# Second attention: the shift's turn in the last step of a group, keys before the first maxima, the output product in two column halves

## The edit

Four things. The turn "S" moves from step 12 of a group to step 14, its last, behind the turn "A" in step 13. In the opening the first key product moves ahead of the wait for the queries of group 0, so that every later product moves up by one place, and DVE takes the low half of the last group's queries behind the shift instead of between the maxima. The output product goes into two PSUM banks of 256 columns each; all but the last group's part of both is computed before the last output is needed, and DVE adds and takes statistics half by half. The FFN waits for its scales behind these statistics, and PE's filler matmuls ahead of the FFN become 21 instead of 17.

```diff
-            if t == TS + 2 and g + 1 < G:
-                here.append(turn_of("S", g + 1, 0))
             if t == TS + 3 and g:
                 here.append(turn_of("A", g - 1, 0))
+            if t == TS + 4 and g + 1 < G:
+                here.append(turn_of("S", g + 1, 0))
...
-                if k >= 7 and (k - 7) % 3 == 0:
+                if k in (7, 10):
                     queries(1 + (k - 7) // 3)
             shift(0)
+            queries(G - 1)
...
-            dve.wait_ge(s_y, 1)
-            dve.scalar_tensor_tensor(x_sb[:, 0, :], psum[:, 0, :], 1.0 / L.so, x_sb[:, 0, :], ALU.mult,
-                                     ALU.add).then_inc(s_done, 1)
+            for h in range(2):
+                cols = x_sb[:, 0, h * D // 2:(h + 1) * D // 2]
+                dve.wait_ge(s_y, h + 1)
+                dve.scalar_tensor_tensor(cols, psum[:, h, 0:D // 2], 1.0 / L.so, cols, ALU.mult, ALU.add).then_inc(s_done, 1)
+                dve.wait_ge(s_done, h + 1)
+                dve.bn_stats(side.stats[:, h, :], cols).then_inc(side.s_stats, 1)
...
             queries(query_ops[:each])
-            pe.wait_ge(s_qhi, 1)
...
+            keys(key_ops[:per])
+            pe.wait_ge(s_qhi, 1)
             pe.wait_ge(late.s_low, len(late.tiles))
-            spread = L.NKT + len(rest) // per
+            spread = L.NKT - 1 + len(rest) // per
...
-                if k < L.NKT:
-                    keys(key_ops[k * per:(k + 1) * per])
+                if k < L.NKT - 1:
+                    keys(key_ops[(k + 1) * per:(k + 2) * per])
...
-                    ins = pe.matmul(psum[:, 0, :], aT[:, xp, c, :], woT[:, wp, c, :], start=o == 0,
-                                    stop=o == len(ops) - 1)
+                    ins = pe.matmul(psum[:, h, 0:D // 2], aT[:, xp, c, :], woT[:, wp, c, h * D // 2:(h + 1) * D // 2],
+                                    start=o == 0, stop=o == len(ops) - 1)
...
-            project(0, known // 2)
+            project(0, 0, known)
             take_turn(closing[1])
-            project(known // 2, len(ops)).then_inc(s_y, 1)
+            project(1, 0, known)
+            for h in range(2):
+                project(h, known, len(ops)).then_inc(s_y, 1)
...
-        UNUSED, AHEAD = 7, (17, 16)
+        UNUSED, AHEAD = 7, (21, 16)
...
-            dve.wait_ge(s_before, 1)
             dve.wait_ge(w.s_scales, 80)
-            step(dve.bn_stats(stats[:, :], x_sb[:, 0, :]))
-            step(dve.bn_aggr(mv[:, :], stats[:, :]))
+            dve.wait_ge(w.s_stats, 2)
+            step(dve.bn_aggr(mv[:, :], w.stats[:, :, :]))
```

More of the change, by code:

```diff
@@ L1239, in __init__ @@
         self.wmax, self.wscale, self.winv = (sb(n, [P, self.NI], F32) for n in ("wmax", "wscale", "winv"))
-        self.rows = sb("rows", [self.NI, P], F32)
+        self.rows, self.stats = sb("rows", [self.NI, P], F32), sb("stats", [P, 2, 6], F32)
         self.given = norm_w
@@ L1251, in begin @@
             sem(n) for n in ("turned", "placed", "flip", "flipped", "scales"))
-        self.steps = 0
+        self.s_stats, self.steps = sem("stats"), 0
     def raw_of(self, g):
@@ L1793, in _ @@
                 take_turn(turn)
-                if k < L.NKT:
-                    keys(key_ops[k * per:(k + 1) * per])
+                if k < L.NKT - 1:
+                    keys(key_ops[(k + 1) * per:(k + 2) * per])
                 elif k < spread:
-                    queries(rest[(k - L.NKT) * per:(k - L.NKT + 1) * per])
+                    at = (k - L.NKT + 1) * per
+                    queries(rest[at:at + per])
                 else:
@@ L1827, in _, with project @@
             ops = [(c, wp, xp) for c in range(CO) for wp, xp in PASSES]
-            def project(a0, b0):
+            def project(h, a0, b0):
                 for o in range(a0, b0):
@@ L1863, in int8_ffn @@
         res = sb("res", [P, D], F32)
-        stats = sb("stats", [P, 6], F32)
         mv = sb("mv", [P, 2], F32)
@@ L1895, in _ @@
         def _(pool):
-            pool.wait_ge(s_before, 1)
+            pool.wait_ge(s_before, 2)
             pool.memset(hid[:, I:IP], ROUND).then_inc(s_pad, 1)
```

## What the kernel has to compute

```python
x = x + xattn0(layernorm(x), ctx_4096)      # 32 heads, 8 of keys and values, 4 x 1601 context rows
x = x + routed_ffn(layernorm(x))            # 64 experts of rank 8, top 16
x = x + xattn1(layernorm(x), ctx_4096)      # the part that is changed
x = x + int8_ffn(x)                         # its statistics are changed

def xattn1(latents, context, Wq, Wk, Wv, Wo):
    H, KV, HD = 16, 4, 96
    hidden = concat([context, latents], axis=1)               # 1601 + 256 = 1857 keys
    q, k, v = latents @ Wq.T, hidden @ Wk.T, hidden @ Wv.T    # 4 groups of 4 query heads
    attn = softmax(q @ k.T / sqrt(HD))
    return (attn @ v) @ Wo.T

def int8_ffn(x):
    x = x * rsqrt(mean(x * x) + 1e-6) * norm_weight
    q, s = quant(x)                                           # symmetric int8, scale per token
    h = silu(q @ quant(Wg).T) * (q @ quant(Wu).T)             # with the scales put back
    return quant(h) @ quant(Wd).T
```

## Where the time went without the edit

| | |
|---|---|
| median of 3 runs | 412.77 us (411.23 to 454.0) |
| the profiled execution | 410.72 us, span 408.9 us (cores 406.6 to 408.9) |
| PE busy | 379.1 us (93%) |
| DVE busy | 289.1 us (71%) |
| ACT busy | 256.9 us (63%) |
| POOL busy | 222.3 us (54%) |
| steps of the second attention | about 278.8 to 377.2 us |
| granted clock, 250 to 389 us | 1.00 |
| granted clock, 389 to 409 us | 0.90 |

### Its profile

The page is one execution under the profiler, slowest core; times in us unless marked ns, Lnnn a source line. Parts: engine busy times, 40 slices in busy tenths (PEclk is TensorE's granted clock), DMA queues, the critical chain, the costliest instruction groups (busy, mean ns, idle before and its releaser), DMA issues.

```text
span 408.9 us, 8226 instructions; the slowest of 8 cores (406.6 to 408.9 us)
## 1 busy us (share of the span) xinstructions
PE 379.1 (93%) x3317; PEld 190.9 (47%) x3317; DVE 289.1 (71%) x460; ACT 256.9 (63%) x390; POOL 222.3 (54%) x261
## 2 busy tenths in 40 slices
PE   5889989999999999999999999899979999999985
PEld 2444723233333333333335556764656666666433
DVE  3779687978797878784015646698978999950454
ACT  2754257876777777768763232536877897998232
POOL 4025034976966577654131385545667888888020
PEclk9998999999999999999999999999999999999989
DMA  7986761011120111210001125410232333201600
GB/s 189 314 169 158 108 187 52 2 52 53 33 72 24 30 53 54 57 46 2 2 3 51 53 73 160 156 28 2 69 94 74 112 99 109 73 0 28 166 0 26
DMA packets 15793, 31.01 MB, mean 76 GB/s; under 512 B 2095, under 2 KB 5449, under 8 KB 15721
## 3 DMA queue, kind: packets, MB, share of 16 engines
q1 hardware_dynamic: 15755, 30.48, 27.0%
HBM read 28.86 MB, written 1.62 MB: 75 GB/s over the span
## 4 chain that ended last, share of the span: by engine, by line
PE 56%; DVE 16%; ACT 15%; DMA 8%; issue 4%; SPq 1%; DVEq 0%; ACTq 0%
PE a_ps L790 10%; ACT a_p L496 8%; PE a_ps L807 7%; PE a_ps L749 5%; PE a_ps L776 5%; DMA a_v<-in_wq 5%; DVE a_mpart L1617 5%; PE a_ps L1759 5%; DMA hT<-in_norm_w 3%; PE a_ps L1775 3%; PE a_ps L831 3%; PE a_ps L811 2%; PE f_ps L1148 2%; PE f_ps L1999 2%; DVE f_wmax L1307 1%
## 5 line engine op out<-in xcount | busy, mean ns | idle before, releaser
L584 DVE TENSOR_REDUCE a_mpart<-a_ps 128x2 f32<-128x1024 f32 x96 | 113.7, 1220 | 18.9 <-PE a_ps L749 17.7
L496 ACT ACTIVATE a_p<-a_ps 128x1024 f32<-128x1024 f32 (+1 forms) x104 | 104.7, 1022 | 32.5 <-PE a_ps L776 30.8
L1477 POOL TENSOR_TENSOR loan<-loan 128x512 f16<-128x512 f32 (+1 forms) x60 | 71.4, 1202 | 25.6 <-ACT loan L1562 25.0
L790 PE MATMUL a_ps<-a_p,a_v 128*32 128x256 f32 (+1 forms) x832 | 66.2, 391 | 0.2 <-ACT a_p L496 0.2
L1759 PE MATMUL a_ps<-a_q,a_k 98*128 98x512 f16 (+1 forms) x180 | 48.9, 379 | 0.2
L1617 DVE TENSOR_REDUCE a_mpart<-a_ps 128x1 f32<-128x512 f32 (+1 forms) x64 | 38.5, 634 | 9.3 <-PE a_ps L1736 8.7
L1561 ACT ACTIVATE loan<-a_ps 128x512 f32<-128x512 f32 (+1 forms) x60 | 36.6, 610 | 12.3 <-PE a_ps L1759 11.6
L1775 PEld LDWEIGHTS a_ps<-a_v,loan 128*128 128x128 f16 (+1 forms) x480 | 36.6, 96 | 15.2 <-ACT a_wo L1551 2.0
L776 PE MATMUL a_ps<-a_q,a_k 64*128 64x512 f16 (+1 forms) x208 | 40.7, 388 | 0.9 <-ACT a_p L496 0.8
L1775 PE MATMUL a_ps<-a_v,loan 128*128 128x194 f16 (+1 forms) x480 | 40.4, 227 | 1.1 <-ACT a_wo L1551 0.6
L749 PE MATMUL a_ps<-a_k,a_q 64*128 64x512 f16 (+1 forms) x224 | 33.8, 334 | 4.2 <-ACT a_p L496 3.2
(11 more groups left out here) (250 smaller groups left out, 619.2 us busy)
## 6 DMA issues: line engine op xcount, KB each, us to landing
a_k<-in_ctxT SPq DMA_DIRECT2D x4, 800.5 KB, 13.5
a_aT<-in_wq SPq DMA_DIRECT2D x12, 256.0 KB, 2.7
a_stage<-in_wo SPq DMA_DIRECT2D x12, 256.0 KB, 2.7
f_raw<-in_Wd SPq DMA_DIRECT2D x4, 688.0 KB, 7.4
f_raw<-in_Wg SPq DMA_DIRECT2D x5, 512.0 KB, 3.6
f_raw<-in_Wu SPq DMA_DIRECT2D x5, 512.0 KB, 3.9
a_v<-in_wq SPq DMA_DIRECT2D x2, 512.0 KB, 13.1
a_v<-in_wo SPq DMA_DIRECT2D x1, 1024.0 KB, 7.1
```

The costliest lines, as they stand in the source:

```text
L496: act.activation(p_buf[0:n, e % NP, :, :], psum[0:n, bank:bank + 2, :], ACT.Exp, scale=float(HD) ** -0.5).then_inc(s_exp, 1)
L584: ins = dve.tensor_reduce(parts[:, :, m], psum[:, bank:bank + 2, 0:ln], AX, ALU.max)
L790: ins = pe.matmul(oT[row:row + VW, :], v_all[0:n, t, s * NG + g, :], p_buf[0:n, e % NP, s, r * QL:(r + 1) * QL], start=t == 0, stop=t == T ...
L1477: pool.tensor_tensor(p16[0:n, buf, 1, :], p32[0:n, buf, :], p16[0:n, buf, 0, :], ALU.subtract).then_inc(s_plo, 1)
```

## Forecast, written ahead of the run

In the 60 steps PE was the engine to keep fed, with DVE next in the first group and ACT in the last. Steps +1.3, opening -0.3 and FFN -0.5 gave +0.5 on 411 to 412.8 us: 412.3 us, between 409.5 and 415.0.

## Timing with the edit

Change in run time: -0.3%.

The changed kernel takes 409.55 us (median) against 410.91 us for the kernel before: ratio 0.997, 95% interval 0.9957 to 0.9984. A small gain, about 1.2 us. The profiled execution took 409.01 us, span 407.2 us; the rows of after are of core 0, the slowest, where no other is named.

The account below looks back on a forecast made before the run.

Parts of the forecast that it names:

- The filler matmuls end about when the quantized x comes, and change nothing.: Ahead of the FFN: PE's filler matmuls were to end about when the quantized x arrives, with no effect on time.
- The steps lose 1.3 us.: 60 steps, passages between groups: score waits for ACT's copy of the turn; first loses 0.7 us, other two 0.3 each.
- The strongest way to the other side, 409 us.: Steps: exponentials run far enough ahead to hide ACT's copy, keeping all 2.4 us; with opening and FFN, 409 us.
- The opening, -0.3: Opening: little gain, 0.3 us, as PE still runs the values and five filler matmuls before the turn.
- The output product and the statistics, -0.5: At the FFN: half of 0.69 us of statistics and some of the add go behind PE, saving 0.5 us.

## Afterwards

### Why the time fell in the range and the direction did not hold

The measured 409.55 us lay in the range of 409.5 to 415.0 us, by 0.05 us, and within 2% of the kernel before, as forecast at 0.95. But the sum said +0.5 us, and the kernel became about 1.2 us faster. That the range still held owes something to luck: its base, 411 to 412.8 us, lay above the kernel before, whose median is 410.91 over 20 runs where the first three had given 412.77, and its lower end just took in the result. The work apart from the clock moved by about the forecast sum, and a term that the prediction had put at nothing outweighed it.

The main cause of the gain is TensorE's granted clock in the FFN. "A core fell" means below that its granted clock dropped for a few microseconds. Before, the 24 gate and up matmuls took 6.43 to 6.51 us on 5 of 8 profiled cores, where the clock had fallen, and 4.82 us on the other three; after the change they took 4.82 us on all 8. With 21 filler matmuls (their results are unused) instead of 17 ahead of the quantized x put into the kernel before, and nothing else, the ratio was 0.9957 (0.9936 to 0.9977), a gain no smaller than the 0.997 of the whole change. With 17 fillers and all the rest of the change it was 0.9958 (0.9933 to 0.9983): there the product in halves had brought the quantized x sooner, PE idled for 0.69 us, and none of the 8 profiled cores lost time in this block. Apart from the clock the kernel became slower: the steps grew by 1.2 us, the opening shrank by 0.3 and the stage from the output product to the quantized x by 0.3, together +0.6 us on most profiled cores, close to the forecast +0.5.

One path from before to after has a run for each step of it, in mean span per core (standard error of a change in brackets):

| added | mean span | change | by the nominal loss to the clock | by the rest |
|---|---|---|---|---|
| the turn in step 14 | 407.64 | +0.38 (0.22) | -0.80 (0.18) | +1.17 (0.17) |
| the new opening, the product in halves | 406.73 | -0.91 (0.25) | -0.46 (0.20) | -0.43 (0.22) |
| 21 fillers for 17 | 406.28 | -0.45 (0.18) | -0.49 (0.15) | +0.03 (0.17) |

The column of the clock also holds falls in the first 44 us, in code that the change does not touch, and the last row is of a different batch of runs from the two above it. The column of the rest is the one that the traces bear out: +1.2 us for the turn, -0.6 for the opening and the product.

- **"The filler matmuls end about when the quantized x comes, and change nothing."** This step failed. Before, they ended early enough that PE idled for 1.12 to 1.40 us, and what the prediction put at nothing was 1.7 us on 5 of 8 cores in the block behind. Over all kernels profiled, where this idle time was 0.69 us or less, none of 40 cores fell; where it was 1.12 to 1.55 us, 9 of 24 did. The page of before shows no more than the 0.90 of the last 20 us, on the slowest core, and the prediction had quoted neither that nor the 6.4 us block. With 21 fillers in the kernel before the mean core won 0.58 us; with 13 in the changed kernel 3 of 8 cores fell, and the device time was back at the ratio 0.9991. The Trainium skill ("TensorE: Matmul & The Clock Gate", section "What's actually happening") says that the throttled state is the default and activity releases it, between 1.2 and 2.4 GHz; the windows at 0.67 and 0.60 behind idle times of 1.28 and 1.61 us agree with it.
- **The steps lose 1.3 us.** The sum was right (98.2 us before, 99.4 after, first score to the start of the output product: +1.2), but its terms were not. Of the three passages from one group of heads to the next, the first was to lose 0.7 and won 0.80; the other two were to lose 0.3 each and lost 1.01 and 1.03. That the errors cancelled was luck. In the first, the transposes of the side task (which rounds and turns the FFN's weights) were taken to wait for DVE's rounding that ended at 303.21. They do not: after the change they ran at 300.96, before that rounding began (301.51), and waited for ACT, as the trace of before had named it. So PE kept the 1.6 us that it had waited for DVE and paid 0.84 for ACT's copy of the turned shift, which the next score needs. In the second, the transposes wait for POOL's rounding, which ended 24.99 us after the group's first score (24.97 before the change), so what PE saved ahead of it was lost in waiting; turn and copy then came wholly behind the transposes, 1.60 us from these to the score instead of 0.45. The third has the same pattern.
- **The strongest way to the other side, 409 us.** Its number came near, and its mechanism did not happen: the copy was not hidden behind the exponentials. The score waited for it in all three passages, 2.2 us in all.
- **The move of the turn** (four small matmuls that turn the softmax shift of the next group, from step 12 of a group to step 14) **has a second side** that the sum did not have. It takes out an idle time of 1.6 us of PE, behind which 6 of 24 profiled cores fell and took 0.9 to 1.0 us longer for the steps. With the turn in step 14 none of 32 fell there, and none of 8 did where the turn stayed in step 12 and this idle time was filled with matmuls. By these counts it is worth an estimated 0.25 us per core (6/24 of 1.0), against 1.2 us of schedule. The 0.80 less of nominal loss in the table is more than that; the traces do not show that the move did the rest of it.
- **The opening, -0.3:** right. From the first transpose to the first score it went from 27.7 to 27.4 us on every profiled core. The fillers behind the values bound it, as said.
- **The output product and the statistics, -0.5:** right in kind, somewhat less: from the start of the output product to the transposes of the quantized x, 13.1 us became 12.7 on most cores. It also shortened PE's idle time there from 1.12 to 0.69 us, at 17 fillers: 1 of 8 profiled cores had fallen in the FFN with the longer one, none with the shorter. What that is worth is not resolved.

What stays open: how the clock's gain divides between the FFN, the steps and the first 44 us in executions that were not profiled, since they give one mean clock per core. And why, behind the same 1.12 us of idle time and the same 17 fillers, 4 of 6 cores fell in the profiled execution of the kernel before and 1 of 8 in that of the kernel with only the turn moved.

### What to carry to other kernels

An idle time of TensorE is priced twice: by itself, if it lies on the path, and by the clock of the matmuls behind it, even if it does not. Before calling fillers, or a wait of 1 to 2 us, free of effect, read the windows of the granted clock behind it on every core: here 5 of 8 paid and 3 did not, and the time of the kernel is that of the slowest. And when work moves to a later place in an in-order queue, add up what stands serially between it and its consumer there, passage by passage. Here the move of the turn did not pay: with the turn back in step 12 the mean core of the changed kernel took 405.83 us instead of 406.28. Last, a loss summed up over a whole execution does not say where it arose: most falls of the clock lay in a stage that the change does not touch.

### What the runs showed of the hardware

An idle time of 1.1 to 1.6 us ahead of a dense block was enough for the granted clock to fall behind it, on a part of the cores, in the same execution and at the same place of the program. Its length alone does not settle it. In the FFN 9 of 24 cores fell behind 1.12 to 1.55 us. Some 14 us into the same executions, where PE waits for the first inputs, none of 35 cores fell behind 0.86 to 2.01 us and 26 of 29 behind 2.08 to 3.76 us. And at 36 us 8 of 64 cores fell with no idle time longer than 0.45 us in the 5 us before. The price of one fall was 1.7 us in the dense block of the FFN and 0.9 to 1.0 us in the steps, though the windows there add up to the same nominal loss, 1.7 us; that waits in the steps absorb the difference is likely and not shown. Outside the places named the granted clock stood at 1.00 through the second attention on all eight cores of every profiled execution.
